# Causal attention on one core: maxima items placed behind score matmuls by a build-time plan

**Profiler page.** How to read it: one execution, slowest core, us unless ns; L and a number is a source line. 1 busy time by engine, 2 the same in 40 slices (tenths; PEclk the granted TensorE clock), 3 DMA queues, 4 the chain that set the end, 5 groups by cost and what they waited for, 6 DMA issues and landing times.

```text
span 1109.1 us, 20004 instructions
## 1 busy us (share of the span) xinstructions
PE 1006.8 (91%) x6280; PEld 391.3 (35%) x6280; DVE 822.5 (74%) x1083; ACT 691.9 (62%) x1471; POOL 263.3 (24%) x435
## 2 busy tenths in 40 slices
PE   8999899999999999899899999999998899999972
PEld 5565433333333333233333333333333232344321
DVE  4577776777676767668767776777788898589797
ACT  3444576767666767567666766776665465777730
POOL 4444401020102010120112011201111100555543
PEclk9999999999999999999999999999999899999995
DMA  5666400012011201120102010201021240235501
GB/s 162 208 184 212 121 12 2 7 35 68 5 33 35 65 5 36 31 68 8 35 11 80 14 35 4 81 20 35 6 69 35 73 81 1 46 97 145 154 29 48
DMA packets 71786, 66.39 MB, mean 60 GB/s; under 512 B 15112, under 2 KB 65608, under 8 KB 71684
## 3 DMA queue, kind: packets, MB, share of 16 engines
q1 hardware_dynamic: 71684, 65.10, 21.0%
HBM read 43.25 MB, written 21.35 MB: 58 GB/s over the span
## 4 chain that ended last, share of the span: by engine, by line
PE 72%; DVE 19%; issue 3%; ACT 3%; DMA 1%; POOL 1%; SPq 1%; POOLq 0%; DVEq 0%; ACTq 0%
PE ps_acc L694 22%; PE ps_max L668 20%; PE ps_score L713 18%; DVE block_max L941 11%; PE ps_score L587 5%; PE ps_score L594 2%; ACT PR L893 2%; PE ps_max L671 2%; DVE stats L1055 1%; DMA end_slots<-heads_out 1%; PE ps_acc L568 1%; DVE end_slots L1065 1%; DVE amax L1074 1%; PE ps_max L768 1%; DVE V L1065 0%
## 5 line engine op out<-in xcount | busy, mean ns | idle before, releaser
L941 DVE TENSOR_REDUCE block_max<-ps_max 128x2 f32<-128x1024 f32 (+3 forms) x640 | 655.9, 1062 | 234.8 <-PE ps_max L668 160.2
L893 ACT ACTIVATE PR<-ps_score 128x512 f32<-128x512 f32 (+3 forms) x1280 | 602.7, 536 | 273.0 <-PE ps_score L713 267.7
L713 PE MATMUL ps_score<-QS,KS 99*128 99x512 bf16 (+3 forms) x1280 | 378.5, 352 | 26.6 <-ACT PR L893 18.8
L668 PE MATMUL ps_max<-KS,QS 96*128 96x512 bf16 (+3 forms) x1280 | 358.3, 350 | 41.2 <-DVE block_max L941 38.2
L694 PE MATMUL ps_acc<-PR,VG 128*32 128x512 f32 (+3 forms) x2560 | 301.6, 543 | 0.0
L713 PEld LDWEIGHTS ps_score<-QS,KS 99*128 99x128 bf16 x1280 | 108.2, 97 | 339.7 <-ACT PR L893 236.9
L668 PEld LDWEIGHTS ps_max<-KS,QS 96*128 96x128 bf16 x1280 | 120.7, 98 | 161.0 <-DVE block_max L941 82.0
L1163 POOL TENSOR_SCALAR_AFFINE_SELECT PR<-PR 128x512 f32<-128x512 f32 x128 | 81.3, 636 | 331.5 <-ACT PR L893 331.5
L671 PE MATMUL ps_max<-mask_q,ident_b 128*128 128x128 bf16 x512 | 102.8, 221 | 0.0
L694 PEld LDWEIGHTS ps_acc<-PR,VG 128*32 128x32 f32 x2560 | 50.6, 108 | 95.9 <-ACT PR L893 52.9
L1171 POOL CAST max_parts<-neg_max 16x128 bf16<-16x128 f32 (+1 forms) x31 | 8.8, 283 | 273.0 <-ACT neg_max L876 272.1
(11 more groups left out here) (122 smaller groups left out, 475.3 us busy)
## 6 DMA issues: line engine op xcount, KB each, us to landing
QS<-qparts SPq DMA_DIRECT2D x192, 64.0 KB, 2.3
KS<-kparts SPq DMA_DIRECT2D x192, 64.0 KB, 2.3
qparts<-end_slots SPq DMA_DIRECT2D x16, 384.0 KB, 5.2
kparts<-end_slots SPq DMA_DIRECT2D x16, 384.0 KB, 5.7
PR<-in_L_attn_x SPq DMA_DIRECT2D x8, 512.0 KB, 4.4
heads_out<-accS SPq DMA_DIRECT2D x124, 32.0 KB
end_slots<-in_L_attn_x SPq DMA_DIRECT2D x4, 512.0 KB, 9.7
out_y<-end_slots SPq DMA_DIRECT2D x8, 256.0 KB, 2.1
```

The lines of the kernel that those rows point to most:

```text
L668: m = pe.matmul(bank[:, 0:w], QS[0:STACK, p, i // TPC, j, i % TPC * P:i % TPC * P + P], KS[0:STACK, p, b, j, 0:w], start=True, stop=not diag)
L713: pe.matmul(bank[:, 0:CH - s], KS[:, p, kb // TPC, j, kb % TPC * P:kb % TPC * P + P], QS[0:KROWS, p, c, j, s:CH], start=True, stop=True).t ...
L893: act.activation(PR[:, k % 4, j, 0:w], ps_score[:, score_slot(pos), 0:w], ACT.Exp, scale=SCALE).then_inc(s_exp, 1)
L941: dve.tensor_reduce(block_max[:, h * PAIR:h * PAIR + PAIR, i, b], ps_max[:, slot_at:slot_at + PAIR, 0:w], AX.X, ALU.max).then_inc(s_reduce ...
```

**Old kernel.**

| what | value |
| --- | --- |
| median time of 3 runs (lowest to highest) | 1116.11 us (1112.25 to 1116.22) |
| profiled execution: its time, its span | 1110.95 us, 1109.1 us |
| TensorE matmul (PE) busy | 1006.8 us, 91% |
| TensorE weight load (PEld) busy | 391.3 us, 35% |
| VectorE (DVE) busy | 822.5 us, 74% |
| ScalarE (ACT) busy | 691.9 us, 62% |
| GpSimd (POOL) busy | 263.3 us, 24% |
| mean granted TensorE clock | 0.981 of full speed |
| chain of waits that ended last | PE 72%, DVE 19%, ACT 3%, issue 3% |

**Task.**

```python
Q, K, V = (proj(Wq), proj(Wk), proj(Wv))                  # (2, 16, 2048, 16), float32
O = _flash_attention(Q, K, V, BLOCK, scale)               # causal softmax(scale * Q K^T) V
...
x = _layernorm(x + _L0_attn_ref(x, Wq, Wk, Wv, Wo), axis=-1)
x = _layernorm(x + _L0_ffn_ref(x, rhs), axis=-1)          # int8 rows times int8 weights
```

**Modification.** The old plan issued items in proportion to the columns of score work done, any number of them behind a score. The new one simulates TensorE and VectorE at build time, in units of one TensorE column: an item costs TensorE its columns, at least 256 for a matmul, and 128 more for each mask; it costs VectorE 340 plus 2.5 for each element of a row; a step costs its scores, the product with the values of the step `LAG` earlier, and 576 more. Behind each score at most one item is placed, where its slot is expected to be free within `early` columns and the VectorE time placed so far, times `pace`, does not exceed TensorE's time. The first pair that places all items is taken, with the smallest `early` and for it the largest `pace`. The work itself, the order of the items and the plan of the first stage are the same; `LAG` keeps its value of 2.

```diff
+    LAG, BATCH = 2, 1
+    FORM, LOAD, READ, READ_FROM = 576, 256, 2.5, 340
+
     def quota(stream):
 
-        total, seen, n, out = sum(ITEM_COLS[m] for _, m in stream), 0, 0, []
-        for k, (c, kb) in enumerate(STEPS):
-            out.append([])
-            for j in range(HG):
-                done = cols(range(k)) + (j + 1) * (CH - skip(c, kb))
-                while n < len(stream) and seen + ITEM_COLS[stream[n][1]] <= done * total / cols(range(NS)) + PAIR * CH:
-                    seen += ITEM_COLS[stream[n][1]]
-                    n += 1
-                out[k].append(n)
-        assert n == len(stream)
-        return out
+        made = lambda m: PAIR * (max(ITEM_COLS[m] // PAIR, LOAD) + (P if ITEMS[m][1] == ITEMS[m][0] // TPC else 0))
+        read = lambda m: READ_FROM + READ * ITEM_COLS[m]
+
+        def place(pace, early):
+            at, done, free, seen, n, out = 0, 0, [0] * MAX_SLOTS, 0, 0, []
+            for k, (c, kb) in enumerate(STEPS):
+                out.append([])
+                for j in range(HG):
+                    at += max(CH - skip(c, kb), LOAD)
+                    if n < len(stream) and free[n % MAX_SLOTS] <= at + early and seen * pace <= at:
+                        at = max(at, free[n % MAX_SLOTS]) + made(stream[n][1])
+                        done = max(done, at) + read(stream[n][1])
+                        free[n % MAX_SLOTS] = done
+                        seen += read(stream[n][1])
+                        n += 1
+                    out[k].append(n)
+                if k % BATCH == BATCH - 1:
+                    at += FORM + sum(HG * (CH - skip(*STEPS[k - back])) for back in range(LAG, LAG + BATCH))
+            return out if n == len(stream) else None
+
+        return next(out for early in range(0, 16 * CH, CH // 2) for pace in range(160, -1, -2)
+                    for out in [place(pace / 100, early)] if out) if stream else [[0] * HG for _ in STEPS]
...
-    LAG = 2
```

**Forecast.** The prediction took TensorE, running its queue in order, to bound the kernel. It summed 1116 - 23 (slot waits) - 8 (drained pipeline) + 7 (exponential waits, crowded stretch) to 1094 us, range 1076 to 1112.

**After the run.** New time over old: 0.9578, so faster.

The new kernel takes 1067.06 us (1064.13 to 1070.6); the old one, run beside it, 1114.18 us (1110.75 to 1116.22). The ratio is 0.9578, with a 95% interval of 0.9542 to 0.9614: 47 us less. The forecast was 1094 us, in a range of 1076 to 1112 us.

What follows compares the result with a forecast made beforehand.

Steps and rivals of the forecast that it cites:

- The direction: Whole kernel: faster with chance 0.77, same 0.14, slower 0.09; the change removes no work, only stalls on TensorE's path.
- About 60% of the recorded waits for VectorE go: TensorE's waits for VectorE to free a maxima slot: about 60% of 38.2 us goes, 23 us.
- 8 us of drained pipeline: TensorE's matmul pipeline drains at each stall: some 0.17 us at each of 50 stalls removed, 8 us by estimate.
- The change can only move the waits for maxima slots: TensorE's waits: only the 38.2 us for maxima slots can move; the 18.8 us for exponentials may rise.
- 7 us back: Scores with less work between them wait more for exponentials, and the crowded stretch stays short: 7 us against the gain.
- crowded stretch: The stretch with most items, 840 to 975 us, has 11.3 us in 23 stalls and stays short of VectorE time.
- Narrow items come in bunches: Two or three narrow items behind one score, with two slots; the 96x128 matmuls have 13.0 us of idle before them.
- The sum: Whole kernel: 1116 - 23 - 8 + 7, given as 1094 us.
- The way to the other side: Bare scores make each of 320 steps wait 0.12 us more for an exponential: 38 us back, about 1123 us; slower 0.09.

Runs made afterwards that it cites:

- second search: New kernel with item places written out by a search also counting scores after a product with the values as 0.09 us later to ScalarE: 1046.41 us, ratio 0.9402.
- first search: New kernel with item places written out, at most one behind a score, by a search counting reuse of maxima slots and score banks: 1047.8 us, ratio 0.9416.

**Why the prediction was wrong.**

The main cause of the 47 us is the number of items that the new plan gives to each step: it follows VectorE's time, so that an item's matmul mostly finds its maxima slot free. Measured from start to start against the shortest distance usual behind a matmul of that width, matmuls of items start 27.2 us less late in five steady groups (34.8 to 7.6 us). The second cause is the place of the items within a step: it decides whether a score waits for its bank, the piece of PSUM that ScalarE's exponential has to free. Matmuls of scores start 9.4 us less late (21.2 to 11.8 us). Together this is the 36.6 us by which these groups became shorter. Two runs part the causes. With the new numbers of items per step, moved late within the step, items stay 8.3 us late and scores become 34.5 us late; with the old numbers, moved early, scores fall to 11.8 us and items stay at 37.0 us. Which of the new plan's two conditions (a slot expected to be free, a limit on VectorE's time) does more is not shown by any run.

- *The direction, and that the gain is in stalls and not in work.* Right. TensorE's busy time stays at 1000 us, and the recorded waits of TensorE for VectorE fall from 38.2 us to 12.1 us.
- *About 60% of the recorded waits for VectorE go, 23 us, and some 8 us of drained pipeline with them.* Nearly right: 26.1 us of records went. By the starts, items in groups 0 to 6 come 30.1 us late in place of 64.6 us, 34 us less, where 31 us was forecast. With VectorE's reductions halved and the old plan kept, the old kernel gains 45 us while 31.1 us of records go, so a recorded wait was less than its cost.
- *The change can only move the waits for maxima slots; scores with less work between them wait more for exponentials, 7 us back, crowded stretch included.* This is the step that failed, by its sign: scores in groups 0 to 6 start 19.2 us late in place of 29.1 us, 9.9 us less, and the recorded waits for exponentials fall from 18.8 to 12.7 us. The new plan gives every step but the last one of group 6 at least one item, mostly behind the first or second score, so that the fourth score, which reuses the first one's bank, more often finds it free. The old plan paced items by columns and left narrow steps bare, with no item ahead of the fourth score: 12.6 us in five groups were fourth scores of bare steps of 128 and 256 columns. What was forecast does show in steps of 512 columns, whose fourth scores went from 2.3 to 7.1 us late in these groups; narrow steps gave back more, from 13.6 to 2.2 us. With the new counts kept and the items moved behind the later scores, the kernel took 1094.4 us, 27 us more than the new plan; with the last places ahead of the fourth score it took 1068.9 us. With exponentials an eighth as long in both, the late places still lost 19 us: the way from a score to the reuse of its bank also holds the score's passage, 0.42 us or more, and in some steps a copy on ScalarE of 0.59 us, so the length of the exponential is only a part of this cost.
- *Narrow items come in bunches, two or three behind a score, and the stalls sit there.* The bunches are overstated: two items share a score at 4 of 160 places of a steady group. But the places are dear: the old plan with at most one item behind a score took 1097.2 us, 15 us less than the old kernel. That the stalls sit at narrow items is right: of the 34.8 us that items start late in five groups, 29.0 us were matmuls of fewer than 512 columns, and 0.9 us are left.
- *The crowded stretch stays short of VectorE time.* Right: the group with 114 items, group 6, went from 138.9 to 136.6 us only, and falls to 121 us (old plan) and 124 us (new plan) when reductions are halved. Places written out by a search, which took the whole kernel to 1046.4 us, brought it to 129.2 us, so the new plan's own model had left 7 us there; the old plan with the limit of one item, at 134.1 us, is also better than the new plan in this group.
- *The sum.* The terms as written, 1116 - 23 - 8 + 7, add up to 1092 us and not to 1094. They make 24 us of gain, and 47 us were measured: items gave some 3 us more than forecast, scores 9.9 us in place of a loss of 7 us, which is 17 us, and some 3 us stay open. The two profiled executions differ by 40.3 us, of which 36.6 lie in groups 1 to 5 and 2.3 in group 6; the new one was 3.5 us above its median and the old one 3.2 us below. The new one has a stretch at a lower granted clock in group 0 (0.63 of full speed from 126 to 140 us, where the old one has 1.00). By estimate this is some 10 us at 1.2 GHz, which cost up to 5 us.
- *The way to the other side, every step losing 0.12 us and the time 1123 us.* It didn't come. Items behind the later scores show its price: 27 us, from the new plan's 1067.1 us.

The Trainium skill, "Perfetto Trace Analysis", section "Identifying the Most-Contended Engine", says that matmul busy time is a poor measure of how close TensorE is to its limit, since matmuls are pipelined. This trace agrees: TensorE was 91% busy before, and 47 us were still to be had with the same matmuls; places found by a search saved 66 us.

**What to carry to other kernels.**

Place filler work by the time of every engine that holds a buffer, not by its share of columns, and put it ahead of the instruction that reuses a buffer: here the fourth score, as there are three banks. Before you size a stall from idle time in records of matmuls, compare start with start, since a part of each wait lies under the record before it, and short steps with nothing to fill them lose time too, here 12.6 us in five groups. Where one engine's work holds up a stretch, as VectorE's does in the group with 114 items, a better order returns less than a cut of that work: 2 to 10 us of 139 here, against 18 us with the old plan's reductions halved.

**What the runs showed of the hardware.**

The first score of a step reaches ScalarE later in some groups than in others. In the old kernel, where ScalarE has nothing else to do, a first score of 512 columns takes about 0.50 us from its start to that of its exponential in 76 of 92 cases in groups 1 to 4, and 0.43 us in nearly all 91 in groups 0, 5, 6 and 7; other scores take 0.42 us. The same step in groups 2 and 5:

```profile
391.66 0.60 PE L713 MATMUL ps_score<-QS,KS 99*128 99x512 bf16 x2
392.16 1.08 ACT L893 ACTIVATE PR<-ps_score 128x512 f32<-128x512 f32 x2 [0.85 <-PE ps_score L713]
```

```profile
734.80 0.60 PE L713 MATMUL ps_score<-QS,KS 99*128 99x512 bf16 x2
735.22 1.08 ACT L893 ACTIVATE PR<-ps_score 128x512 f32<-128x512 f32 x2 [0.77 <-PE ps_score L713]
```

Groups 1 to 4 are the ones inside a loop of the program. The first exponential of a step also waits for an earlier product with the values. In the loop the value of this second wait is worked out in a register, and the trace has that operation of ScalarE's queue 140 times, all between 239.9 and 691.3 us, behind the wait for the score and 0.08 us before the exponential; outside the loop the second wait is a constant and is over before the score comes. So the extra 0.08 us goes with the loop and not with the product ahead of the score. The second search counted it as a matter of the product, and its 3.0 us over the first search in five groups is no measure of it.

The granted clock fell once where the old kernel's profile shows no fall. The stretch from 126 to 140 us, first the new kernel, then the old one:

```profile
126.00:140.00 14.00, 12.39 (x51) 4.09 (x52) 7.12 (x7) 6.48 (x18) 5.15 (x9) 0.63 0.42 125
```

```profile
126.00:140.00 14.00, 12.90 (x89) 4.63 (x87) 11.59 (x13) 10.53 (x27) 3.84 (x8) 1.00 0.25 70
```

A mean of 0.63 in 14 us is about 10 us at 1.2 GHz and the rest at 2.4 GHz. In both kernels TensorE had just waited 1.7 us for GpSimd. The new kernel with its reductions halved has the same 0.63 in this stretch after the same 1.7 us; the new one with its items ahead of the fourth score has 1.00. Why the clock fell in some runs only stays open.
